# Attention over memory and item scores on eight cores: 32 blocks of 400 key columns against 26 blocks of 424, 23 x 512, 400 and 200

### What does this kernel compute?

```python
# last_memory (512, 512), all_memory (512, 200, 512), mask (512, 50), item matrix (1024, 12500)
q = last_memory @ We.T
k = jnp.einsum('bsh,ih->bsi', all_memory, Ue)
score = jnp.einsum('bsh,h->bs', jnp.tanh(q[:, None, :] + k), Ve[0])
attn = jax.nn.softmax(score, axis=1)
ctx = jnp.einsum('bs,bsh->bh', attn, all_memory)
cat = jnp.concatenate([ctx, last_memory], axis=1)
logits = cat @ item_matrix_transpose
rows = jnp.arange(logits.shape[0])[:, None]
logits = logits.at[rows, mask].set(-1000000000.0)
return jax.nn.softmax(logits, axis=1)
```

### Which lines change?

The memory is cut by columns and not by rows: blocks of 424 columns, 23 of 512 (a full PSUM bank), 400 (two rows) and 200 (one row), 26 in all. A row of 200 may lie in two blocks; each of its parts has a maximum, a sum and a pooled context of its own, and `measure_gaps`, `weigh_parts` and `join` put them together, once for most rows at block 23 and once for the rest at the end. The first block is loaded in four slices by feature tile, over two DMA queues, and its matmuls run with k outermost; 12 matmuls on ones stand before them on TensorE, and the queries stand before the last slice. For block 1 the first tanh and the first weighting precede the split of x. At the end both last scores precede the two filler chunks, and the last block (200 columns) has buffers of its own, is not folded, and has its score by two matmuls. The eleventh early chunk stands after the last block. Items use a ring of 6 slots and 5 that take over attention memory, and the two halves of a chunk's load stand one block apart in the DMA queue.

```diff
-STEP_ROWS = 2
+BLOCK = 512
+NEAR_ROWS, END_ROWS = 2, 1
 X_SLOTS = 4
+PARTS = 2
+LEAST_NEG = 3.4028234e38
 SIDES = 2
 WIDTH = 512
-RING = 7
+RING = 6
 FILLERS = 2
+EXTRA = 5
...
+    HEAD, NEAR, END = x_head_l.shape[2], x_near_l.shape[2], x_end_l.shape[2]
+    step_cols = [HEAD] + [COLS] * FULL_STEPS + [NEAR, END]
+    STEPS = len(step_cols)
+    step_from = [sum(step_cols[:t]) for t in range(STEPS + 1)]
+    S = step_from[-1] // B
     H = KT * P
...
+    segments = []
+    for t in range(STEPS):
+        inside = []
+        for row in range(step_from[t] // S, -(-step_from[t + 1] // S)):
+            start, stop = max(row * S, step_from[t]), min((row + 1) * S, step_from[t + 1])
+            inside.append((row, 1 if start > row * S else 0, slice(start - step_from[t], stop - step_from[t])))
+        segments.append(inside)
+    segments_before = [sum(len(inside) for inside in segments[:t]) for t in range(STEPS + 1)]
...
-    step_of = [2 + (n * (STEPS - 5)) // (EARLY - 1) for n in range(EARLY)]
+    step_of = [2 + (n * (STEPS - 3)) // (EARLY - 1) for n in range(EARLY)]
...
-    slot_of = [n % RING for n in range(EARLY + RING)]
-    cycle = [RING, RING + 1, RING + 2] + [(EARLY + i) % RING for i in range(RING)]
-    slot_of += [cycle[i % len(cycle)] for i in range(len(order) - len(slot_of))]
+    slot_of = [n % RING for n in range(EARLY + RING - 1)]
+    slot_of += [RING + 2, RING + 1, RING, RING + 3, (EARLY - 1) % RING, EARLY % RING, RING + 4]
+    OLD_BLOCKS, AFTER_OLD = slot_of.index(RING + 1), slot_of.index(RING)
+    assert AFTER_OLD == OLD_BLOCKS + 1
+    slot_of += [n % RING for n in range(EARLY + 1, EARLY + 1 + len(order) - len(slot_of))]
...
+        JOIN_AT = STEPS - 3
+        most = slice(0, step_from[JOIN_AT - 1] // S)
+        rest = slice(most.stop, B)
...
-            def load_items(n):
...
+            def load_items(n, parts=range(2)):
...
                     sp.wait_ge(keys_made, (STEPS - 1) * KT)
-                    sp.wait_ge(ctx_made, (STEPS - X_SLOTS + 2) * STEP_ROWS)
-                elif slot > RING:
+                elif slot == RING + 1:
+                    sp.wait_ge(ctx_made, segments_before[STEPS - 3 + parts[-1]])
+                elif slot == RING + 2:
+                    sp.wait_ge(keys_made, (STEPS - 2) * KT)
+                elif slot == RING + 3:
...
+            for k in range(KT - 1):
+                if k % 2 == 0:
+                    sp.dma_start(x[0][:, k, 0:HEAD], x_head_l[k]).then_inc(x_first_loaded[k], 16)
+                else:
+                    sp.dma_start(ue_raw[:, k], ue_l[:, k]).then_inc(ue_loaded[k], 16)
+            sp.dma_start(cat[:, KT:2 * KT], last_l).then_inc(last_loaded, 16)
+            sp.dma_start(we_raw[:], we_l).then_inc(we_loaded, 16)
+            k = KT - 1
+            sp.dma_start(ue_raw[:, k], ue_l[:, k]).then_inc(ue_loaded[k], 16)
+            sp.dma_start(x[0][:, k, 0:HEAD], x_head_l[k]).then_inc(x_first_loaded[k], 16)
             for n, k in enumerate((slice(0, KT // 2), slice(KT // 2, KT))):
-                sp.dma_start(x[0][:, k], x_l[0, :, k]).then_inc(x_loaded[0] if n else x_first_half, 16)
-            for m in range(1, KT):
-                w = slice(m * P, (m + 1) * P)
-                sp.dma_start(ue_raw[:, :, w], ue_l[:, :, w]).then_inc(ue_loaded[m], 16)
-            sp.dma_start(we_raw[:], we_l).then_inc(we_loaded, 16)
-            sp.dma_start(cat[:, KT:2 * KT], last_l).then_inc(last_loaded, 16)
+                sp.dma_start(x[1][:, k], x_l[0, :, k]).then_inc(x_second_loaded[n], 16)
             sp.dma_start(ve[:], ve_l).then_inc(ve_loaded, 16)
-            for t in range(1, X_SLOTS):
+            for t in range(2, X_SLOTS):
                 load_x(t)
-            queue = [(t - X_SLOTS + 1.9, load_x, t) for t in range(X_SLOTS, STEPS)]
-            queue += [(1.5 * n if n < RING else step_of[n - RING] + 1.3, load_items, n) for n in range(EARLY + RING)]
-            for _, load, n in sorted(queue, key=lambda entry: entry[0]):
-                load(n)
-            for n in range(EARLY + RING, len(order)):
-                load_items(n)
+            queue = [(t - X_SLOTS + 1.9, load_x, (t,)) for t in range(X_SLOTS, STEPS)]
+            for n in range(EARLY + RING - 1):
+                begin = max(1.4 * n, step_of[n - RING] + 1.3 if n >= RING else 0)
+                queue += [(begin, load_items, (n, (0,))), (begin + 1, load_items, (n, (1,)))]
+            for _, load, what in sorted(queue, key=lambda entry: entry[0]):
+                load(*what)
+            for n in range(EARLY + RING - 1, len(order)):
+                if n == OLD_BLOCKS:
+                    load_items(n, (0,))
+                else:
+                    load_items(n)
+                if n == AFTER_OLD:
+                    load_items(OLD_BLOCKS, (1,))
...
+                    if c == early[-1]:
+                        pool.wait_ge(cat_made, 2)
...
+            def split_end():
+                act.wait_ge(weighted_made, STEPS * (KT - 1))
+                nc.scalar.activation(end_hi[:], weighted[:, 0:END], ACT.Copy).then_inc(folded_hi_made, 1)
...
-                                         bias=neg_max[:, t % 2, g:g + 1],
-                                         accum_out=denom[:, row:row + 1]).then_inc(attn_made, 1)
+                act.wait_ge(neg_max_made, segments_before[t + 1])
+                if t == STEPS - 1:
+                    act.wait_ge(scores_made, STEPS)
+                elif t >= 1:
+                    act.wait_ge(ctx_made, segments_before[t])
+                for row, part, cols in segments[t]:
+                    nc.scalar.activation(attn_of(t)[:, cols], score_ps[:, t % 2, cols], ACT.Exp,
+                                         bias=neg_max[:, part, row:row + 1],
+                                         accum_out=denom[:, part, row:row + 1]).then_inc(attn_made, 1)
...
+            def weigh_parts(n, rows):
+                act.wait_ge(gaps_made, PARTS * (n + 1))
+                nc.scalar.activation(part_factor[:, :, rows], part_factor[:, :, rows],
+                                     ACT.Exp).then_inc(part_factor_made, 1)
...
+            def take_last_early():
+                act.wait_ge(products_made, EARLY)
+                c = early[-1]
+                nc.scalar.activation(logits[:, cols_of(c)], logit_ps[:, (EARLY - 1) % 2, 0:widths[c]],
+                                     ACT.Copy).then_inc(logits_out, 1)
...
-                if t + 1 < STEPS:
-                    split_x(t + 1, 0)
-                if t > 0:
-                    split_folded(t - 1)
-                if t + 1 < STEPS:
-                    split_x(t + 1, 1)
-                if t == 0:
-                    act.wait_ge(q_copied, 1)
+                tanh(0, m)
...
+            tanh(STEPS - 1, 0)
+            lower_weighted(STEPS - 2)
+            split_folded(STEPS - 2)
+            tanh(STEPS - 1, 1)
+            weigh_first(STEPS - 1)
+            tanh(STEPS - 1, 2)
+            tanh(STEPS - 1, 3)
+            split_end()
+            attention(STEPS - 2)
             attention(STEPS - 1)
+            take_last_early()
+            weigh_parts(1, rest)
...
             def maximum(t):
                 dve.wait_ge(scores_made, t + 1)
-                s = score_ps[:, t % 2, 0:COLS].rearrange("p (g s) -> p g s", g=STEP_ROWS)
-                if t >= 2:
-                    dve.wait_ge(attn_made, (t - 1) * STEP_ROWS)
-                nc.vector.tensor_reduce(neg_max[:, t % 2], s, AX_X, ALU.max, negate=True).then_inc(neg_max_made, 1)
-            def pool_memory(t, g, tiles=range(KT)):
-                dve.wait_ge(attn_made, t * STEP_ROWS + g + 1)
-                cols = slice(g * S, (g + 1) * S)
-                row = t * STEP_ROWS + g
-                for k in tiles:
-                    xs = x[t % X_SLOTS][:, k, cols]
-                    made = nc.vector.tensor_tensor_reduce(xs, xs, attn[:, cols], 1.0, 0.0, ALU.mult,
-                                                          ALU.add, cat[:, k, row:row + 1])
-                if KT - 1 in tiles:
-                    made.then_inc(ctx_made, 1)
-            def normalise(n, rows):
-                dve.wait_ge(ctx_made, rows.stop)
-                nc.vector.reciprocal(denom_rec[:, rows], denom[:, rows]).then_inc(denom_rec_made, 1)
-                dve.wait_ge(denom_rec_made, n + 1)
+                for row, part, cols in segments[t]:
+                    nc.vector.tensor_reduce(neg_max[:, part, row:row + 1], score_ps[:, t % 2, cols], AX_X, ALU.max,
+                                            negate=True).then_inc(neg_max_made, 1)
+            def pool_memory(t, inside, tiles=range(KT)):
+                for n in inside:
+                    row, part, cols = segments[t][n]
+                    dve.wait_ge(attn_made, segments_before[t] + n + 1)
+                    for k in tiles:
+                        xs = raw_of(t)[:, k, cols]
+                        pooled = second[:, k, row:row + 1] if part else cat[:, k, row:row + 1]
```

(161 more changed lines are left out.)

214 lines of the change are left out of this document (121 added, 93 removed).

### What did one profiled run look like?

The page is one execution under the profiler, slowest core; times in us unless marked ns, Lnnn a source line. Parts: engine busy times, 40 slices in busy tenths (PEclk is TensorE's granted clock), DMA queues, the critical chain, the costliest instruction groups (busy, mean ns, idle before and its releaser), DMA issues.

```text
span 407.0 us, 6171 instructions; the slowest of 8 cores (405.7 to 407.0 us)
## 1 busy us (share of the span) xinstructions
PE 381.1 (94%) x2020; PEld 319.4 (78%) x2020; DVE 277.0 (68%) x843; ACT 236.8 (58%) x581; POOL 85.5 (21%) x104
## 2 busy tenths in 40 slices
PE   0999999999999999999999999999999999999960
PEld 0999797997997979979979799799799996333320
DVE  1368867788588585885885858858858988422232
ACT  3367666576576574774774757757757665122232
POOL 3073111011022131220211312212313313111000
PEclk9999999999999999999999999999999999999995
DMA  7999699999995339239239293283293479999808
GB/s 175 318 342 265 182 266 328 324 302 314 313 247 164 84 88 272 90 90 278 83 92 277 84 262 106 82 256 114 81 302 118 127 215 279 295 339 327 301 2 315
DMA packets 20608, 86.47 MB, mean 212 GB/s; under 512 B 5696, under 2 KB 8160, under 8 KB 14176
## 3 DMA queue, kind: packets, MB, share of 16 engines
q1 hardware_dynamic: 17088, 81.67, 65.2%
q0 software_dynamic: 2384, 3.23, 3.2%
q10 hardware_dynamic: 1104, 1.18, 1.0%
HBM read 81.26 MB, written 4.81 MB: 211 GB/s over the span
## 4 chain that ended last, share of the span: by engine, by line
PE 92%; DMA 2%; ACT 2%; DVE 1%; issue 0%; ACTq 0%
PE k_ps L672 70%; PE logit_ps L701 20%; DMA ue_raw<-ue_l 2%; PE score_ps L684 1%; PE logit_ps L711 1%; ACT logits L489 1%; DVE x L543 1%; ACT logits L480 0%; ACTq L493 0%; ACT x_hi L393 0%; DVE logits L623 0%; ACT ue_hi L442 0%; DVE neg_max L535 0%; ACT attn L418 0%; PE score_ps L744 0%
## 5 line engine op out<-in xcount | busy, mean ns | idle before, releaser
L672 PE MATMUL k_ps<-x_hi,ue_hi 128*128 128x400 f32 x512 | 178.4, 348 | 10.9 <-ACT x_hi L393 10.9
L672 PE MATMUL k_ps<-x_lo,ue_hi 128*128 128x400 f32 x512 | 177.7, 347 | 0.0
L672 PE MATMUL k_ps<-x_hi,ue_lo 128*128 128x400 f32 x512 | 177.5, 347 | 0.0
L427 ACT ACTIVATE k_ps<-k_ps,q_t 128x200 f32<-128x200 f32 x256 | 89.2, 391 | 71.5 <-PE k_ps L672 69.8
L672 PEld LDWEIGHTS k_ps<-x_hi,ue_hi 128*128 128x128 f32 x512 | 96.9, 189 | 19.2 <-ACT ue_hi L442 10.9
L526 DVE SCALAR_TENSOR_TENSOR weighted<-k_ps,ve,weighted 128x400 f32<-128x400 f32 x96 | 60.8, 633 | 61.1 <-ACT weighted L436 43.9
L672 PEld LDWEIGHTS k_ps<-x_hi,ue_lo 128*128 128x128 f32 x512 | 97.5, 190 | 0.0
L672 PEld LDWEIGHTS k_ps<-x_lo,ue_hi 128*128 128x128 f32 x512 | 96.9, 189 | 0.0
L353 POOL DMA_INDIRECT mask_bias<-masked_const,where x50 | 52.0, 1041 | 206.7 <-DMA mask_bias<-masked_const,where 200.6
L701 PE MATMUL logit_ps<-items,cat 128*64 128x512 f32 (+1 forms) x416 | 86.9, 569 | 0.5 <-DVE cat L554 0.5
L543 DVE CUSTOM_DVE_ANT_0 x<-x,attn 128x200 f32<-128x200 f32 x256 | 81.2, 372 | 0.7 <-ACT attn L418 0.6
(11 more groups left out here) (62 smaller groups left out, 146.4 us busy)
## 6 DMA issues: line engine op xcount, KB each, us to landing
items<-items_l SPq DMA_DIRECT2D x48, 1024.0 KB, 12.6
x<-x_l SPq DMA_DIRECT2D x31, 800.0 KB, 5.7
probs_out<-logits SPq DMA_DIRECT2D x7, 256.0 KB, 4.4
mask_bias<-logits POOLq DMA_DIRECT2D x1, 1562.5 KB, 16.2
mask_now<-mask_bias POOLq DMA_DIRECT2D x12, 128.0 KB, 5.8
we_raw<-we_l SPq DMA_DIRECT2D x1, 1024.0 KB, 12.7
items<-items_end SPq DMA_DIRECT2D x4, 212.0 KB, 16.2
x<-x_l SPq DMA_DIRECT2D x2, 400.0 KB, 6.0
```

Source lines behind the costliest of these rows:

```text
L427: made = nc.scalar.activation(th[:, m, cols], th[:, m, cols], ACT.Tanh, bias=q_t[:, m, row:row + 1])
L672: made = nc.tensor.matmul(k_ps[:, m, 0:COLS], weights[:, k, w], moving[:, k], start=(k == 0 and n == 0), stop=(k == KT - 1 and n == 2))
```

### How long did it take before?

| | before |
|---|---|
| time, median of 3 | 408.34 us (407.55 to 408.37) |
| profiled execution, slowest core | span 407.0 us; cores 405.7 to 407.0 us |
| TensorE busy | 381.1 us, 94% of the span |
| VectorE busy | 277.0 us, 68% |
| ScalarE busy | 236.8 us, 58% |
| GpSimd busy | 85.5 us, 21% |
| chain that ended last | TensorE 92%: keys (L672) 70%, item products (L701) 20% |
| mean DMA rate | 212 GB/s, 86.47 MB |

### What was predicted before the run?

The prediction took TensorE to bound the kernel wherever the change acts. It summed 408.3 - 4.9 (pace) - 6.0 (start) - 1.2 (end) + 0.6 (new waits) = 396.8 us, range 389.5 to 401.0.

### Did it help?

Run time went down by 0.91%.

The changed kernel took 404.85 us, the kernel before 408.11: a ratio of 0.9909 (95% interval 0.9884 to 0.9935). It is faster, by 3.3 us and not by the 11.5 us that were forecast, and 404.85 lies outside the range of 389.5 to 401.0. One of the five executions of the changed kernel took 455.46 us, with one die at a lower clock, and is left out of the ratio, which is not the quotient of the two times (0.992).

The account below looks back on a forecast made before the run.

Parts of the forecast that it names:

- the start: Up to block 1: small slices, an earlier start and a warmed clock put its begin at 20 us, 6 us less.
- pace: TensorE after block 0: 1,200 matmuls in place of 1,488, each with 15.4 ns fixed, and 24 fewer columns: 4.9 us less.
- new waits: In the key blocks: the first join and extra row parts load VectorE more, perhaps 0.6 us of waits added.
- the end: Before the late products: 1.7 us of waiting go, the longer join takes about 0.5 back, 1.2 us less.
- block 1 can't begin before its x is loaded and split: Ahead of block 1: its x, landing at 18.75 us before the change, limits its begin, put at 20 us.
- A warmed clock: TensorE in block 0: full pace from the start, counted within the 6 us less before block 1; no size of its own.
- a weight load and not the columns sets the pace: Case for TensorE's matmuls: wider blocks hide the weight load, and the time falls to about 383 us; no chance given.
- it goes purely by the column: Case for TensorE's matmuls: 182.1 ns is all columns, the 4.9 us becomes 0.5, the time 401 us; no chance given.
- The other side: Blocks of 512: VectorE can't keep up with row parts, half a microsecond in each of 24 blocks, 409 us; slower 0.03.

### Why the forecast had the right sign and missed the size

The change made the kernel faster, 404.85 us against 408.11, where 396.8 was forecast. The main cause of the miss is the start. The second block of keys (block 1) was put at 20 us, 6 us earlier than before; on the slowest core of the profiled execution it began at 28.45 us, 2.6 us later than the 25.87 us before. That is 8.45 us off, beside 8.05 us by which the time was off. On the same core the key blocks from there on gained 3.5 us, where 4.3 were forecast (4.9 of pace less 0.6 of new waits), and the end 1.9 us, where 1.2 were: these two misses nearly cancel.

**The step that failed: "block 1 can't begin before its x is loaded and split", taken as if that alone set it.** The x was there near 19 us, as forecast. Three other things set the start, and on the slowest core they add up: the first slice at 10.4 us, 12.9 us of TensorE's own work, 2.6 us of slow clock in it and 2.4 us of waiting give 28.3 us.

- *The order on ScalarE, the largest that a run could undo.* The split of block 1's x was put behind the first tanh and weighting, and the tanh can't begin before the last slice of block 0, since block 0 goes through the feature tiles one by one and all four banks of keys end with the last. So TensorE waited 2.4 to 3.2 us on every core, with the data in SBUF for some 7 us on the slowest, and on seven of eight cores ran on at 1.2 GHz behind it. With only the split moved ahead of the tanh the kernel took 401.39 us, 3.5 us less than the changed kernel, or 2.3 us by the ratios to the kernel before (0.9853 against 0.9909). Against the kernel before, this wait is nearly all of the 2.6 us by which block 1 came later. The prediction listed neither this order nor what it does to TensorE, though the order stood in the diff.
- *The clock.* "A warmed clock" was counted as certain. The 12 matmuls on ones end at 6.3 us; on the slowest core the first slice was ready at 10.38, the granted clock was 0.50 until 16.2 us, and matmuls of 424 columns started 353 ns apart in place of 193: 16 of them, 2.6 us. The kernel before had paid about as much (7.17 us for its first 24 matmuls, 4.37 at full pace), so a gain that was counted didn't come. With 30 matmuls in place of 12 none ran slow, and the latest core began block 1 at 25.8 and not 28.45 us; yet the time stayed at 405.23 us. A longer warm-up alone bought nothing back. The Trainium skill, page "TensorE: Matmul & The Clock Gate", section "Part 1: The HAM clock gate (the "warmup" mystery)", gives 1.2 GHz for an idle array and 2.4 GHz for a busy one; the trace agrees, with 0.50 behind 4.1 us of idle time and 1.00 from 16.2 us on.
- *TensorE's own work.* Even without wait and slow clock block 0 and the queries need 12.9 us (10.48 to 23.35 us on a core of the kernel with the split moved and 30 matmuls on ones). To begin block 1 at 20 us the first slice would have to be ready at 7.1. From a first slice at 10.4 us on the slowest core, block 1 can't begin before 23.3 us. The sum took 20 us from the landing of the data and never set this beside it; the slices don't bring the first one much earlier on the slowest core (first key matmul at 10.38 us, 10.92 before).

**The pace: right in kind, somewhat better than forecast.** A matmul of 512 columns takes 227.1 ns (10.90 us for 48) where 400 columns took 182.1 ns. At 2.4 GHz 512 columns would be 213.3 ns, so 13.8 ns come on top, and not the 15.4 read at 400 columns. With the clock kept up, the blocks from 1 on took 305.8 us, and 315.62 before: 6.2 us less after the moved chunk, not 4.9. Seven cores of the changed kernel show 3.3 to 4.7 us of it, because the wait ahead of block 1 leaves matmuls of that stage at the slow clock (1.6 us) and because of the new waits told below; the eighth, whose clock stayed up, shows 6.1. That a weight load and not the columns sets the pace, by which the time would have been 383 us, is out: the pace grew with the columns, and in the last block matmuls of 200 columns start 111 ns apart (7.51 us for 48 of them and 12 of 400). That it goes purely by the column, by which it would have been 401, is out too: 512 columns would then take 233 ns.

**The end: right.** The wait before the late products was to give back 1.2 us; 1.9 were measured between the slowest cores (0.9 to 1.0 against most cores before). Nothing stands between scores and products any more.

**The new waits: right in kind, undersized.** 0.6 us were put on VectorE's account. The join of most rows in block 23 holds VectorE for 3.6 to 4.6 us (a copy of early logits of 0.6 in between), and on some cores TensorE then waits for the scores of that block: 0.9 us on the slowest core of the changed kernel, and up to 2.1 us in the kernels with further edits, on four cores with 1.8 us of slow clock behind it. With that join taken out of block 23 the key blocks took 305.8 us on three cores, and no core had such a wait, but the longer join at the end cost 0.2 to 1.6 us there. The wait comes on single cores and the slowest core makes the time, which is how it can hide a gain of the others: with ten matmuls in the wait ahead of block 1 four cores needed 305.7 to 306.0 us, and cores 1 and 4, at 309.4 and 309.6, were the slowest of a kernel that took 404.46. What decides which core waits is not shown. VectorE instructions that fall in with a mask addition of GpSimd's take longer, but four cores of the changed kernel had such an addition inside the join and didn't wait.

**The other side**, a steady loss on each block of 512 columns because VectorE can't keep up, didn't come: between block 1 and the join no core of the changed kernel shows a wait.

What remains between 401.3 us, with the split first and a warmed clock, and the forecast 396.8 is mostly the start again: block 1 at 24.4 us on the slowest core and not 20. The wait for the scores of block 23 and the slow clock behind it cost that core 3.8 us; the better pace took back about half of it (309.6 us for the blocks from 1 on, where the forecast comes to 307.7).

### What carries over to other kernels?

When the first block of a pipeline is reordered so that its results end together, everything queued behind those results on the helper engines starts late: put the preparation of block 1 ahead of the first consumer of block 0, as its data are there earlier. Take a start as the later of two chains, the landing of data and the engine's own work from its first slice, and read both on the slowest core. A gain on an engine that runs at 95% can be seen in the time only if every core gets it, so look at the spread of the cores before a single core's chain.

### What did the runs show of the hardware?

- A float32r matmul with weights of 128 x 128 starts 182.1 ns after the last at 400 columns and 227.1 ns at 512. At 2.4 GHz the columns alone would take 166.7 and 213.3 ns. At 200 columns it is 111 ns, where the columns alone would take 83.3: what comes on top of the columns is not a constant (28, 15 and 14 ns). The Trainium skill, page "TensorE: Matmul & The Clock Gate", section "Back-to-back issue gap", gives N/2.4 + 2.5 ns for an isolated warm matmul, by which 512 columns would take 215.8 ns; here the measurement differs by 11 ns a matmul, and it decides.
- While GpSimd adds float32 tiles of 128 x 512 (1.16 to 1.59 us), one VectorE instruction takes 1.2 to 1.35 us where its like takes 0.2 to 0.36. It met the pooling and the join, three times in 13 us on the core shown. The Trainium skill, page "Trainium Architecture — The Big Picture", section "What this means for kernel authors", says that VectorE and GpSimd share a port pair of SBUF under an exclusive lock; the trace agrees with that, as each stretched instruction starts within 0.5 us of a start on GpSimd and ends 0.07 to 0.24 us behind that addition.
- A short wait can cost more than itself, and need not. After waits of 1.8 to 2.0 us for the scores matmuls of 400 columns ran 333 ns apart, the pace of 1.2 GHz, on four cores (1.8 us more); after waits of 1.7 us on one core and 2.1 us on two others, at the same place, they ran 182 ns apart. The 2.4 to 3.2 us of waiting ahead of block 1 of the changed kernel were followed by 1.2 GHz on seven cores, and by 2.4 GHz on the eighth.
